# Decoder attention step schedule moved later, score products issued in pairs, one copy moved from GpSimd to ScalarE

## What was changed

Most pieces of a step are moved one or two steps later (the transposed maxima, their landing and move, the six banks, values, denominators, spread, return, scaling). The spread of the reciprocals is done by ScalarE instead of GpSimd. The score products of steps k+3 and k+4, the two row tiles of one head, are issued together in each odd step k; the number ahead that VectorE works with stays 3, and there are still two banks. The output projection of the two row tiles goes to two halves of one bank and no longer waits for the first tile's residual; the four router transposes of a batch are issued in one step. The units get new steps.

```diff
@@ -425,9 +425,9 @@
 
         STEPS = TB * H1
         CK = 3
-        U_K, U_Q, U_V = 1, 2, 5
-        ROWS_OF = {3: (0, 0), 4: (1, 0), 6: (0, 2), 7: (1, 2), 8: (0, 4), 9: (0, 6), 10: (1, 4), 11: (1, 6)}
-        UNIT_AT = ((11,), (13, 14), (16, 17), (19,), (21,), (23, 24), (26,), (28,), (33,), (35,), (37,), (40,))
+        U_K, U_Q, U_V = 1, 2, 6
+        ROWS_OF = {3: (0, 0), 4: (1, 0), 5: (0, 2), 7: (1, 2), 8: (0, 4), 9: (0, 6), 10: (1, 4), 11: (1, 6)}
+        UNIT_AT = ((12,), (14, 15), (18, 19), (22,), (24,), (26,), (28, 29), (33,), (35,), (37,), (39,), (43,))
         RESTS = (U_K, U_Q)
         FIRST_BANKS = (2, 5, 6)
 
@@ -445,9 +445,9 @@
             return max(j for j, (_, p) in ROWS_OF.items() if 2 * p <= h0)
 
         SCORE_BANKS = 2
-        TURN_AT, LAND_AT, MOVE_AT = 6, 7, 8
-        BANK_AT = (10, 11, 12, 14, 15, 16)
-        VALUES_AT, AWAY_AT, DEN_AT, SPREAD_AT, RETURN_AT, ATT_AT = 18, 19, 21, 22, 24, 25
+        TURN_AT, LAND_AT, MOVE_AT = 7, 8, 9
+        BANK_AT = (12, 13, 14, 16, 17, 18)
+        VALUES_AT, AWAY_AT, DEN_AT, SPREAD_AT, RETURN_AT, ATT_AT = 20, 21, 23, 24, 26, 27
         SPLIT_AT = 5
         TAIL = (GROUPS - 1) * TB * HPV + ATT_AT + 1 - STEPS
         ATT_STEPS = 3
@@ -485,21 +485,21 @@
         REDUCE_AT, SUMS_AT, VE_AT, RSTD_AT = (9, 11, 14, 16), (13, 15), 20, 28
         FIRST_REDUCE_AT, FIRST_SUMS_AT, FIRST_VE_AT = (11, 13, 16, 18), (15, 20), 22
         SECOND_REDUCE_AT, SECOND_SUMS_AT, SECOND_VE_AT, SECOND_RSTD_AT, SECOND_NORM_AT = (0, 1, 2, 3), (4, 4), 5, 8, 9
-        PROJ_AT, RES_AT = ((18, 19), (20, 21)), (20, 22)
-        E_VE_AT, E_POW_AT, E_RSTD_AT, E_NORM_AT = 22, 24, 25, (26, 26)
-        E_TURN_AT, E_COPY_AT, E_LOGITS_AT, E_TAKE_AT = (27, 29), (28, 30), 31, 31
+        PROJ_AT, RES_AT = (20, 21), (22, 23)
+        E_VE_AT, E_POW_AT, E_RSTD_AT, E_NORM_AT = 23, 24, 26, (26, 27)
+        E_TURN_AT, E_COPY_AT, E_LOGITS_AT, E_TAKE_AT = 28, (29, 29), 30, 31
         ZERO_PIECES = 13
-        SELECT_AT = tuple(range(10, 21))
-        HEAD_HIGH_AT, HEAD_HALF_AT, HEAD_TURN_AT, HEAD_RANKS_AT, HEAD_LOW_AT, HEAD_COPY_AT = 13, 25, 27, 29, 31, 33
+        SELECT_AT = tuple(range(14, 25))
+        HEAD_HIGH_AT, HEAD_HALF_AT, HEAD_TURN_AT, HEAD_RANKS_AT, HEAD_LOW_AT, HEAD_COPY_AT = 14, 28, 30, 32, 34, 36
         HEAD_BANK = 2
         E_VE, E_POW, E_NORMED, E_LOGITS, E_TAKEN, E_STEPS = 1, 2, (3, 4), 9, 10, 10
         SEL_LESS, SEL_EXP, SEL_DONE, SEL_STEPS = 1, 2, 3, 3
 
         def e_turned(b, r):
-            return E_STEPS * b + (6 if last_batch(b) else 5 + 2 * r)
+            return E_STEPS * b + 6
 
         def e_copied(b, r):
-            return E_STEPS * b + (7 + r if last_batch(b) else 6 + 2 * r)
+            return E_STEPS * b + 7 + r
         LATE_TURN_AT, LATE_LOGITS_AT, LATE_EXP_AT = 1, 2, 5
         LATE_SELECT_AT = {4: (0,), 5: (1, 2, 3), 6: (4, 5, 6), 7: (7, 8, 9, 10)}
 
@@ -890,13 +890,6 @@
                     rows = x[:, bass.ds(TB * b + r, 1), :].rearrange("p t d -> p (t d)")
                     pool.tensor_tensor(rows, rows, bproj[:], ALU.add).then_inc(d_bias, 1)
 
-            def spread_rec(b, gi):
-
-                pool.wait_ge(d_den, second_of(group(b, gi) + 1))
-                after(pool, d_rx, second_of(group(b, gi)))
-                pool.sem_inc(pool_turn, 1)
-                pool.tensor_copy(recX[:], rec[:].unsqueeze(3).broadcast_to([P, TB, HPV, P // HPV])).then_inc(d_rx, 1)
-
             GATHER_STEP = STEPS // (TB * TOPK)
             SUM_AFTER = (6, 10)
             CONTEXT_AT = 10
@@ -949,8 +942,6 @@
                         e_power(b - 1)
                     if at == CONTEXT_AT and b and to_come(b + 1):
                         context(b + 1, 1 - s)
-                    if n_at := group_at(b, at, SPREAD_AT):
-                        spread_rec(*n_at)
                     if (n + 1) % 4 == 0:
                         long_work(b, n // 4)
                 if b == BATCH - 2:
@@ -993,8 +984,6 @@
             context(1, 1)
             for b in range(BATCH):
                 pool_batch(b, b % 2, b // 2)
-            for gi in range(2, GROUPS):
-                spread_rec(BATCH - 1, gi)
             e_power(BATCH - 1)
             for b in range(1, BATCH):
                 f_rest_nT(b)
@@ -1200,6 +1189,12 @@
                 after(act, d_pv, H1 * b + HPV * (gi if i >= 3 else gi - 1))
                 act.activation(pT_bank(gi, i), ps[:, 5 + i % 3, :], ACT.Exp).then_inc(d_exp, 1)
 
+            def d_spread(b, gi):
+
+                act.wait_ge(d_den, second_of(group(b, gi) + 1))
+                after(act, d_rx, second_of(group(b, gi)))
+                act.copy(recX[:], rec[:].unsqueeze(3).broadcast_to([P, TB, HPV, P // HPV])).then_inc(d_rx, 1)
+
             def d_away(b, gi):
                 act.wait_ge(d_pv, H1 * b + HPV * (gi + 1))
                 after(act, d_att, away_done(b, gi - 1) if gi else ATT_STEPS * NG1 * b)
@@ -1263,6 +1258,8 @@
                         d_exps(*n, i)
                 if n := group_at(b, k, AWAY_AT):
                     d_away(*n)
+                if n := group_at(b, k, SPREAD_AT):
+                    d_spread(*n)
                 if last_batch(b):
                     f_head(k)
                 for u, j, part, parts in units_at(b, k, 1):
@@ -1703,7 +1700,8 @@
                 if den_bank(b, gi) == HEAD_BANK:
                     pe.wait_ge(f_low, LOW_CHOSEN)
                 else:
-                    pe.wait_ge(d_mx, STEPS * b + TB * HPV * gi + DEN_AT + AHEAD - 1)
+                    before = TB * HPV * gi + DEN_AT + AHEAD - 1
+                    pe.wait_ge(d_mx, STEPS * b + (min(before, STEPS) if last_batch(b) else before))
                 ones_at = ident[:].rearrange("p (q e d) -> p q e d", q=HPV, e=2)
                 for t in range(TB):
                     last = mm(ps[:, den_bank(b, gi), NKP + HPV * t:NKP + HPV * (t + 1)], attU[:, t * P:(t + 1) * P], ones_at[:, :, 1 - gi % 2, 0], True, True)
@@ -1720,23 +1718,23 @@
                     last = pe.transpose(ps[:, 3, t * P:(t + 1) * P], recX[:, t, :, :].rearrange("p h n -> p (h n)"), ident[:])
                 last.then_inc(d_rx, 1)
 
-            def d_project(b, t, part):
-                if part == 0:
-                    pe.wait_ge(d_att, ATT_STEPS * NG1 * (b + 1))
-                    after(pe, d_x, TB * b + t)
-                for g in range(part * NG1 // 2, (part + 1) * NG1 // 2):
-                    last = mm(ps[:, 3, D:2 * D], attN[:, g, t * P:(t + 1) * P], wproj[:, g, :], g == 0, g == NG1 - 1)
-                if part:
-                    last.then_inc(d_pr, 1)
-
-            def e_turn(b, r):
-
-                pe.wait_ge(e_in, E_STEPS * b + E_NORMED[1] if r == 0 else e_copied(b, 0))
+            def d_project(b, t):
+
+                pe.wait_ge(d_att, ATT_STEPS * NG1 * (b + 1))
+                after(pe, d_x, TB * b)
+                for g in range(NG1):
+                    last = mm(ps[:, 3, t * D:(t + 1) * D], attN[:, g, t * P:(t + 1) * P], wproj[:, g, :], g == 0, g == NG1 - 1, skip_group_check=True)
+                last.then_inc(d_pr, 1)
+
+            def e_turn(b):
+
+                pe.wait_ge(e_in, E_STEPS * b + E_NORMED[1])
                 pe.wait_ge(d_x, TB * (b + 1))
                 pe.wait_ge(d_att, att_read(b + 1, 0))
-                for c in range(DC):
-                    last = pe.transpose(ps[:, 3, D + c * P:D + (c + 1) * P], nS[:, r, c * P:(c + 1) * P], ident[:])
-                last.then_inc(e_in, 1)
+                for r in range(TB):
+                    for c in range(DC):
+                        last = pe.transpose(ps[:, 3, r * D + c * P:r * D + (c + 1) * P], nS[:, r, c * P:(c + 1) * P], ident[:])
+                    last.then_inc(e_in, 1)
 
             def e_logits(b, bank, at):
 
@@ -1790,8 +1788,9 @@
             def d_step(b, s, i, k):
                 if n := group_at(b, k, DEN_AT):
                     d_dens(*n)
-                if n := at_step(b, k + AHEAD):
-                    d_scores(*n, s if k + AHEAD < STEPS else 1 - s)
+                for ahead in (AHEAD, AHEAD + 1) if k % 2 else ():
+                    if n := at_step(b, k + ahead):
+                        d_scores(*n, s if k + ahead < STEPS else 1 - s)
                 if n := group_at(b, k, TURN_AT):
                     d_turn_max(*n)
                 for bank, at in enumerate(BANK_AT):
@@ -1802,13 +1801,13 @@
                 if n := group_at(b, k, RETURN_AT):
                     d_return(*n)
                 for t in range(TB):
-                    if k in PROJ_AT[t] and not (isinstance(b, int) and b == 0):
-                        d_project(b - 1, t, PROJ_AT[t].index(k))
+                    if k == PROJ_AT[t] and not (isinstance(b, int) and b == 0):
+                        d_project(b - 1, t)
                 for u, j, part, parts in units_at(b, k):
                     d_unit(u, j, (part,) if parts > 1 else (0, 1))
                 if not (isinstance(b, int) and b == 0):
-                    if k in E_TURN_AT:
```

(19 more changed lines are left out.)

## The program it belongs to

```python
def _L1_xattn_ref(x, context, w_qkv, w_proj, b_proj):
    B, N, C = x.shape                                  # 8, 256, 256
    H = 16
    D = C // H                                         # 16
    qkv = (x @ w_qkv.T).reshape(B, N, 3, H, D).transpose(2, 0, 3, 1, 4)
    q, k, v = (qkv[0], qkv[1], qkv[2])
    kv = context.reshape(B, 77, 2, H, D).transpose(2, 0, 3, 1, 4)
    k = jnp.concatenate([kv[0], k], axis=2)            # 333 keys
    v = jnp.concatenate([kv[1], v], axis=2)
    attn = jnp.einsum('bhnd,bhmd->bhnm', q * D ** (-0.5), k)
    attn = jax.nn.softmax(attn, axis=-1)
    out = jnp.einsum('bhnm,bhmd->bhnd', attn, v)
    return out.transpose(0, 2, 1, 3).reshape(B, N, C) @ w_proj.T + b_proj
# around it: x = x + tanh(g_xattn) * attention(layernorm(x), ctx), then the low-rank mixture
```

## Baseline

| what | value |
|---|---|
| time, median of 3 runs | 1541.38 us |
| the profiled execution's own time | 1539.17 us |
| its span | 1537.4 us |
| TensorE busy in the span | 1337.0 us (87%) |
| attention of block 1, 741.5 to 1216 us of the span | 474.5 us |
| TensorE, VectorE, ScalarE, GpSimd busy in that stretch | 344.28, 253.90, 194.47, 235.61 us |
| granted TensorE clock in that stretch | 0.84 of full speed |

### Profiler output for the unedited kernel

One profiled execution on the slowest core, in us unless ns is written; L12 is line 12 of the kernel. 1 busy time (PEld: TensorE's weight loads), 2 busy tenths in 40 slices (PEclk: granted clock), 3 DMA queues, 4 the chain that ended last, 5 costly groups with the idle time before them and its releaser, 6 DMA issues. The chain is left out here.

```text
span 1537.4 us, 29593 instructions
## 1 busy us (share of the span) xinstructions
PE 1337.0 (87%) x7992; PEld 1065.7 (69%) x7992; DVE 808.8 (53%) x2154; ACT 629.0 (41%) x1462; POOL 528.2 (34%) x596
## 2 busy tenths in 40 slices
PE   6999898999999999995667776777867799999998
PEld 4887666777777777773455555565654699999997
DVE  7979634333333333334644554555557476666666
ACT  2443633444444444441333433444434344444443
POOL 1004343333333333316766546546261111111110
PEclk8999999999999999997788888898888999999999
DMA  4024046775766576334421111111110000000000
GB/s 103 0 86 126 4 127 193 212 227 178 209 178 188 158 211 197 117 90 128 134 70 42 48 51 48 46 51 38 37 62 15 8 15 15 14 14 14 14 7 15
DMA packets 106195, 134.20 MB, mean 87 GB/s; under 512 B 30131, under 2 KB 90131, under 8 KB 106099
## 3 DMA queue, kind: packets, MB, share of 16 engines
q1 hardware_dynamic: 62627, 59.05, 13.2%
q0 software_dynamic: 15456, 48.62, 11.5%
q10 hardware_dynamic: 28016, 25.31, 4.9%
HBM read 100.66 MB, written 32.01 MB: 86 GB/s over the span
## 5 line engine op out<-in xcount | busy, mean ns | idle before, releaser
L786 POOL DMA_INDIRECT xg<-n_rows,idx x191 | 181.1, 948 | 300.8 <-DVE wS L2254 230.3
L1321 PE MATMUL ps<-wgu,xT 128*128 x764 | 259.2, 462 | 0.7 <-ACT xT L1107 0.7
L1321 PE MATMUL ps<-wdn,hT 88*128 (+1 forms) x892 | 228.3, 381 | 4.8 <-ACT hT L1143 2.4
L2428 DVE TENSOR_REDUCE nmx<-ps 128x1 f32<-128x333 f32 x256 | 125.6, 496 | 174.3 <-PE ps L1321 171.5
L1201 ACT ACTIVATE pT<-ps 128x512 f32<-128x512 f32 x192 | 114.5, 597 | 241.7 <-PE ps L1321 230.4
L815 POOL DMA_INDIRECT yg<-y_rows,slotG x128 | 123.5, 965 | 146.1 <-DVE nmx L2428 94.1
L1321 PEld LDWEIGHTS ps<-wdn,hT 88*128 88x128 f32 x892 | 154.1, 190 | 23.5 <-issue 4.9
L1321 PEld LDWEIGHTS ps<-wgu,xT 128*128 128x128 f32 x764 | 129.9, 190 | 42.4 <-issue 1.4
L2257 DVE TENSOR_TENSOR hC<-sg,ps 128x176 f32<-128x176 f32 x191 | 64.5, 338 | 170.8 <-ACT sg L1117 170.3
L2260 DVE COPY hT<-ps 88x256 f32<-88x256 f32 x191 | 80.3, 420 | 131.1 <-PE ps L1417 131.1
L1117 ACT ACTIVATE sg<-ps 128x176 f32<-128x176 f32 x191 | 60.7, 318 | 189.2 <-PE ps L1321 189.2
(11 more groups left out here) (325 smaller groups left out, 2974.0 us busy)
## 6 DMA issues: line engine op xcount, KB each, us to landing
y_rows<-yC ACTq DMA_DIRECT2D x191, 128.0 KB
wgu<-in_wgu SPq DMA_DIRECT2D x64, 352.0 KB
wdn<-in_wdn SPq DMA_DIRECT2D x64, 176.0 KB
xg<-n_rows,idx POOLq DMA_INDIRECT x191, 3.0
kraw<-in_kD SPq DMA_DIRECT2D x8, 308.0 KB, 2.9
x<-in_x SPq DMA_DIRECT2D x4, 512.0 KB, 4.9
n_rows<-nB SPq DMA_DIRECT2D x4, 512.0 KB, 4.4
yg<-y_rows,slotG POOLq DMA_INDIRECT x128, 2.8
```

The lines of the kernel that those rows point to most:

```text
L786: pool.indirect_dma_start(out=xg[:, b % XS, :], out_offset=None, in_=n1_rows, in_offset=bass.IndirectOffsetOnAxis(ap=idx[:, b:b + 1], axis ...
L1321: return pe.matmul(o, lhsT, rhs, start=start, stop=stop, **kw)
L2428: dve.tensor_reduce(nmx[:, gi % 2, t, q:q + 1], ps[:, k % SCORE_BANKS, 0:NK1], AX, ALU.max, negate=True).then_inc(d_mx, 1)
```

## Expected

TensorE, strictly in order, was taken to set the pace of the second attention, idle 130 of 474.5 us. Gains 42 + 15 + 10 + 3 - 10 = 60 us, from 1541 to 1481 us, range 1461 to 1507.

## Timing with the edit

Run time went down by 4.1%.

The changed kernel takes 1477.97 us (median of 4 runs, 1469.53 to 1478.94), against 1541.32 us for the kernel before in the same session: a ratio of 0.9592, 95% interval 0.9546 to 0.9637, or 63 us less. The prediction was 1481 us, but, as the experiments show, two of its terms were far off in opposite directions.

The account below looks back on a forecast made before the run.

Parts of the forecast that it names:

- the copy with its share of clock: Second attention: recX spread moved from GpSimd to ScalarE, 42 us of TensorE's waits gained plus 15 us of clock.
- the later steps with the joined projection: Second attention: 10 us back from waits for transposed maxima and their DMA, 3 us from projecting both tiles at once.
- The largest stall: Second attention: TensorE's 47.3 us in 11 waits for recX, the spread copy late in GpSimd's queue; 42 us counted as gained.
- The later steps: Second attention: more room for the transposed maxima and their DMA, waits of 12.5 and 15.2 us; 10 us counted back.
- The clock: Second attention: each long recX stall leaves TensorE about 4 us at half speed; 15 us counted for about nine stalls.
- The pairs: Score products, two banks: no product removed, 9.2 us wait for maxima may double; within 10 us taken off in all.
- GpSimd's lateness: VectorE's row additions, which need GpSimd's sums: the delay may come back there; within the 10 us taken off in all.
- The way to slower: 128 score pairs each wait one reduction more, 64 us, recX stalls move to row sums: 1605 us; chance of slower 0.04.

## Review

### Why the prediction was right, and where its steps were not

The forecast was 1481 us and the median is 1477.97. The total is right because two terms missed in opposite directions, and that is luck: the copy with its share of clock was put at 57 us and gave 24 to 25 in the unpaired kernels, the later steps with the joined projection were put at 13 us and gave 47.

**The main cause.** Of the 63 us the larger part comes from the new steps, not from the copy on ScalarE. With the steps alone (copy on GpSimd, scores unpaired) the kernel takes 1491.0 us against 1537.6 in the same series, 47 us less; with the copy alone it takes 1512.35 us, 25 us less. The part of the steps is itself made of two. With every group piece (turned maxima to scaling) back at its old step, and all else of the change in place, the kernel takes 1492.85 us, 15 us more than the changed kernel (19 by the ratios). What that kernel has beyond the copy alone is the new places of the units, the joined projection, the joined router transposes and the pairs; it is about 20 us faster (ratios to the kernel before 0.9713 and 0.9844). Which of these makes the 20 us was not run.

Among the group pieces the room in front of the DMA of the maxima counts. With the turn, the landing and the move one step later, so that the move has two steps and not three before the first product that needs it, the kernel takes 1507.61 us, 30 us more than the changed kernel (36 by the ratios), and TensorE's wait for that DMA is 20.8 us and not 0.4. This is the price of that step in this order and not its share of the 63 us: with all group pieces at their old steps the same wait is 25.5 us and the kernel is 15 us faster than that. Idle time is nearly the same in these two traces (97.1 and 99.5 us), busy time is not (329.85 and 341.94), and why stays open.

**The largest stall was found, and counted too high.** The prediction took TensorE's 47.3 us of waits for recX, behind gathers and row sums in GpSimd's queue, as 42 us gained plus 15 us of clock. With the copy alone moved to ScalarE, in the kernel before, the wait fell to 3.5 us, and the kernel gained 25 us (1512.35 us). The failing step is the one from a wait that ends to time that is gained: in that run TensorE's waits for the DMA of the maxima, for VectorE's split of keys and queries (kql) and for ScalarE's query rows (qP) together grew by 21 us. So the idle time fell by 25 us, and the busy time, through which the clock would give time back, by 4 us (5 over the whole execution) and not by 15. Added to the later steps, the copy is worth 24 us (1491.0 to 1467.19 us, both unpaired); with the pairs, and between two series, it is 15 us by the medians and 17 by the ratios (1493.25 and 1477.97 us).

**The later steps were named, and counted too low.** The prediction saw that the maxima and their DMA would have more room, priced it at 10 us of the 27.7 us of waits, with 3 us for the joined projection, and counted no clock for these stalls. The runs give 47 us for the steps with the joined projection and the new places of the units: the waits for the DMA (15.2 us) and the split maxima (12.5) vanish, the wait for recX falls from 47.3 to 26.7 us with the copy still on GpSimd, the busy time falls by 11 us, and the wait for the row maxima grows by 25. The new places of the units, which the prediction gave no term, and the projection, put at 3 us, are with the router transposes the 20 us named above.

**The clock.** The sum had 15 us for it, all from the stalls on recX. TensorE's busy time in the attention fell by 25 us in the whole change, the granted clock there rising from 0.84 to 0.90; it fell by 4 us with the copy alone, 11 with the steps alone, and 24 with both and no pairs. Over the whole execution, where all these traces hold 7990 to 7992 products, the four figures are 29, 5, 15 and 29. So in these traces, one of each kernel, the two parts give back more clock together than one by one; why is not shown. The granted clock falls behind stalls: in the profile after TensorE is busy for 1.82 us of the four from 904 to 908 us, then works throughout the next four at 0.50, which is 1.2 GHz, and the four behind them are at 0.75. That agrees with what the Trainium skill, page "TensorE: Matmul & The Clock Gate", section "What's actually happening", says of the clock: "the default state is throttled, and activity releases the throttle."

**The pairs.** The prediction said that they bring nothing and took off 10 us together with GpSimd's lateness, mostly for the wait on the maxima. It was right that they bring nothing: unpaired, the kernel takes 1467.19 us with the copy on ScalarE and 1491.0 with it on GpSimd, and paired 1477.97 and 1493.25. It was wrong in expecting them to lengthen the wait on the maxima: the wait for the maxima is 32.5 us without and 32.6 with them. It was 9.2 us before and came with the steps: it is 8.8 us with the copy alone, 34.2 with the steps alone, and 15.9 with the group pieces at their old steps. The last two kernels take the same 427 us for the attention, so it does not come from shorter steps. Most of it comes with the later group pieces; how they bring it, no run shows. The gap of 2 us with the copy on GpSimd is inside the spread; the one with the copy on ScalarE is 11 us by the medians and 8 by the ratios, between two series and with overlapping intervals (0.9546 to 0.9637 and 0.9492 to 0.9585). So the 10 us taken off for pairs and GpSimd's lateness are neither confirmed nor refuted in size.

**The way to slower** was one reduction of wait more for each of 128 pairs, 64 us, with the stalls moving from recX to the row sums that VectorE takes from GpSimd. Neither came about: the wait for the maxima is the same without pairs, and among VectorE's waits in the profile after there is none for a row sum of GpSimd's. Its wait for a small intermediate of the norm (r) that GpSimd makes did grow, from 0.4 to 7.9 us.

### What to carry to other kernels

A wait that is removed from an engine that works strictly in order is not time gained in full: ask how long the next waits behind it are, for they may grow when the first one goes (44 us of wait removed, 25 us gained). In a schedule of fixed steps, look at the pieces with the longest way between them, here a landing, two DMA issues and a DMA of together 3.4 us in one measured case, and give them steps enough: one step too few made the kernel 30 us slower, though the wait itself was 21 us. But a step has no price of its own: with the other pieces moved back as well, the wait for the same DMA was 25 us and the kernel only 15 us slower. Do the parts of a change alone and together before giving one of them the credit.

### What the runs showed of the hardware

A small VectorE copy took many times its usual length while GpSimd added rows. In the profile after (start in us, length in us, engine, instruction, idle time before it and what ended it; L902 to L904 are GpSimd's row additions, L2432 is the cast that splits the maxima):

```profile
L2432 DVE CAST hl<-nmx x32: 157/163/2292, 752.4 to 1126.4; 128x8 fp32r<-128x8 f32 x32
...
902.83 1.29 POOL L902 TENSOR_TENSOR yg<-yg 128x512 f32<-128x512 f32 x1
903.23 2.15 DVE L2432 CAST hl<-nmx 128x8 fp32r<-128x8 f32 x1
904.07 1.27 POOL L903 TENSOR_TENSOR yg<-yg 128x512 f32<-128x512 f32 x1
905.41 1.29 POOL L904 TENSOR_TENSOR yg<-yg 128x512 f32<-128x512 f32 x1
905.49 1.50 DVE L2390 SCALAR_TENSOR_TENSOR x<-ysum,tg,x 128x256 f32<-128x256 f32 x1
...
907.91 0.65 PE L1318 MATMUL ps<-kM,qP 112*128 112x334 f32 x1 [1.58 <-DVE nmx L2425]
```

The first line is the cast in all its executions (min, median and max ns). It has a median of 0.163 us and takes 2.15 us here; the kernel before has 0.42 us at most. The same happens at 808.55, 855.07 and 951.47 us (2.16, 2.25 and 2.29 us), each time beside the first two additions of a row sum. The one shown ends at 905.38, just where GpSimd's second addition ends (905.34). The addition x<-ysum takes 1.50 us beside the third, and 0.475 us at its shortest in this stretch. TensorE then waits 1.58 us for the maximum behind them, and from 908 to 912 us it works throughout at a granted clock of 0.50. The Trainium skill, page "SBUF — State Buffer", section "Who interferes with whom", says that VectorE instructions in a 2-port mode, which a cast can enter, contend with GpSimd for a shared pair of ports, that the one that comes second fully blocks, and that VectorE instructions with two SBUF inputs contend with GpSimd's reads. The trace fits that, though it does not show the mode of the cast. It also shows that the cast did not end at the boundary between two GpSimd instructions, in any of the four places. What this costs in the kernel as a whole was not isolated by a run.
